# A tail with tokens on partitions: norm, routing lists and gathers of a Mamba and mixture-of-experts kernel rearranged

## The chip, the cores and the metric

One core of one Trainium2 chip. The metric is the device time of one execution, in microseconds. The kernel before has a median of 13483.69 us over three runs (13472.51 to 13488.46). Its engines are named as in the profile: PE (TensorE matmul), PEld (its weight loads), DVE (VectorE), ACT (ScalarE), POOL (GpSimd), SP (SyncE, which here issues most transfers).

## What is computed

16 images of 224x224x3 and 16 texts of 128 tokens are made into 16 sequences of L = 324 tokens of width 192 (196 patches and 128 text tokens). T = 5184 tokens pass a layer norm, 16 Mamba layers, a final RMS norm with a weight, a residual, and a mixture of experts:

```python
h = patches(x) @ W + b;  h = concat([h, txt], axis=1)            # (16, 324, 192)
h = h + rmsnorm(mamba_16_layers(layernorm(h)), final_norm_w)
n = layernorm(h)
scores = sigmoid(n @ gate_weight.T)                               # 16 experts
topk_score, topk_ids = top_k(scores.T, 648)                       # 648 tokens for each expert
out = (silu(n[topk_ids] @ Wg) * (n[topk_ids] @ Wu)) @ Wd * topk_score
h = h + scatter_add(out) + silu(n @ Ws_g) * (n @ Ws_u) @ Ws_d     # shared expert, width 384
```

## The kernel before

The program is a row of blocks; each engine has its own list of instructions in a block, and the next block begins when all engines have come to the end of theirs.

**embed_and_norm** (L94). Patches are multiplied into `x_T` (channels on 96 partitions, two halves). SP loads one chunk of patches at a time into two buffers (L180) and stores `x_T` of two images to `h_rows` in HBM once ACT has evicted them (L176). PE turns each image to tokens on 108 partitions, DVE measures mean and variance (L222, L226), ACT makes the root (`root`, L290 to L295), DVE writes the normalised rows into `x_R` (L233).

**run_layers**. 16 layers; not touched. POOL's products (L986, L995) and DVE's scans (L924) fill it. It leaves the stream in `x_R`, tokens on partitions: 108 partitions, 576 columns an image.

**scores_and_norm** (L1294). Four groups of four images. For each image ACT squares the row with a sum (L1418), takes log and exp for the root (two table loads a group, L1460 and L1467), scales into `sc_x` (L1433); PE turns it to channels on partitions (`flip`, L1368); DVE multiplies by the final weight and adds the residual loaded from `h_rows` into `x_T` (L1494). PE sums over partitions by a matrix of ones (L1376), DVE centres (L1500), ACT squares (L1439), PE sums again (L1382), ACT makes the root (L1444, L1449), DVE normalises into `nrm` (L1505), PE multiplies with the gate's weights (L1391), ACT and DVE make the sigmoid (L1453, L1510, L1512). At the end the scores are turned so that a partition holds 648 tokens of one expert (L1410, L1484).

**shared_and_choice** (L1531). 48 steps, one for each image and third of the hidden width, with three more to drain. PE: gate and up (L1605), and three steps later the down product of one 108-token piece (L1619), to which it adds twice the stream (L1616), and the turn of `nrm` back to tokens (L1622). ACT: tanh (L1663) and the eviction of both (L1671 to L1673). DVE: the gated pair (L1697, L1702). SP stores `n_rows` (the normalised tokens, for the gathers) and `out`. Into the steps a chain for the top 648 is threaded: in steps 0 to 29 one bit of the threshold each (`try_bit` L1706 and L1709, the count over partitions on PE L1627, `keep_bit` L1714 to L1718), then in steps 30 to 44 the chores that give each token its position in its expert's list.

**place_tokens** (L1799). For each expert DVE makes two factors, `put` (L1828, five products) and `at_lo` (L1833, a comparison), with NH = 3 buffers each, and PE multiplies them in 48 bf16 matmuls of 30 columns (L1849). At the end ACT copies the lists (L1857), DVE sums, ACT writes `index` (L1859). Beside it SP loads the weights of the first two experts into the room of `x_R` (L1875).

**experts** (L1881). POOL gathers 6 x 108 tokens of an expert (L1935, two buffers) and scatters the results with an add (L1945); PE turns the gathered tokens (L1965), multiplies gate and up (L1981 to L1985) and down (L1993).

Of the kernel before, what the change touches and what calls it, by code (L numbers as in the profile page):

```python
# [15 lines left out]
B = 16  # L16
# [29 lines left out]
CH = 8  # L46
# [47 lines left out]
def embed_and_norm(nc, cst, x_T, x_R, h_rows, ins, raw_tables):  # L94
# [33 lines left out]
    with ExitStack() as ctx:  # L128
# [14 lines left out]
        rs = [sb(f"tok_rs{i}", [TS, TPL]) for i in range(2)]  # L143

# [4 lines left out]
        s_st = sem("s_tok_store")  # L149
# [14 lines left out]
        with nc.Block() as block:  # L164
            @block.sync
            def _(sp):
# [4 lines left out]
                kept = h_rows.rearrange("p (c t) -> p c t", c=2)  # L171

                def store(i):
                    at = slice(2 * (i - N_EDGE) * L, 2 * (i - N_EDGE + 1) * L)
                    sp.wait_ge(s_ev, 2 * (i + 1))
                    sp.dma_start(kept[:, :, at], x_T[:, :, at]).then_inc(s_st, 16)  # L176

                for i, (r, c, at, n, image) in enumerate(chunks):
# [6 lines left out]
                    if i == N_EDGE + 1:  # L185
                        sp.wait_ge(s_txt, 32)
                    if i >= N_EDGE + 2:
                        store(i - 2)
                store(N_EDGE + B // 2 - 2)
                store(N_EDGE + B // 2 - 1)  # L190
                sp.wait_ge(s_st, 16 * (B // 2))
# [85 lines left out]
            def _(act):  # L277
# [1011 lines left out]
NH = 3  # L1289
# [4 lines left out]
def scores_and_norm(nc, cst, x_R, x_T, nrm, h_rows, ins, keep):  # L1294

    ident, ones96, s_tok, s_exp, const = cst["ident"], cst["ones96"], keep["s_tok"], keep["s_exp"], keep["loads"]
    with ExitStack() as ctx:
# [6 lines left out]
        fw = sb("fw", [HC, 2])  # L1304
        w_gate = sb("w_gate", [HC, 2, E_N])
        sc_x = [sb(f"f_scx{i}", [TS, TPL, H]) for i in range(GS)]
        ss_x = [sb(f"f_ssx{i}", [TS, TPL]) for i in range(GS)]
        sq_n = [sb(f"f_sqn{i}", [HC, 2, L]) for i in range(2)]
        rs_x = [sb(f"f_rsx{i}", [TS, TPL]) for i in range(GS)]
        rs_n = [sb(f"f_rsn{i}", [HC, L]) for i in range(GS)]  # L1310
        res = [sb(f"f_res{i}", [HC, 2, L]) for i in range(RES)]
# [5 lines left out]
        s_sqx, s_ssx, s_lnx, s_rsx = sem("f_sqx_done"), sem("f_ssx"), sem("f_lnx"), sem("f_rsx_done")  # L1317
        s_scaled, s_stream, s_sum, s_cen = sem("f_scaled"), sem("f_stream"), sem("f_sum"), sem("f_cen")
        s_flip = sem("f_flip")
        s_sqn, s_ssn, s_lnn, s_rsn = sem("f_sqn_done"), sem("f_ssn"), sem("f_lnn"), sem("f_rsn_done")  # L1320
        s_nrm, s_gate, s_ge, s_sig = sem("f_nrm"), sem("f_gate"), sem("f_ge"), sem("f_sig")
        s_tr, s_cp = sem("f_tr"), sem("f_cp")

        def tokens(b):
            return slice(b * L, b * L + L)

        def total(b):
            return ps[0:HC, b % 4, 0:L]

        def flipped(b, c):  # L1330
            return ps[0:HC, 4 + 2 * (b % 2) + c, 0:L]

        def of_x(b, c):
            return x_R[:, b * ROW + c * H:b * ROW + (c + 1) * H]

        def logits(b):
            return ps[0:TS, b % 4, 0:TPL * E_N].rearrange("p (s e) -> p s e", s=TPL)
# [9 lines left out]
        with nc.Block() as block:  # L1347
            @block.sync
            def _(sp):
                sp.dma_start(fw[:, :], ins["fw"]).then_inc(s_w, 16)  # L1350
                sp.dma_start(w_gate[:, :, :].rearrange("p a b -> p (a b)"), ins["w_gate"]).then_inc(s_w, 16)
                for b in range(B):
                    wait(sp, s_stream, 2 * (b - RES) + 2)
                    sp.dma_start(res[b % RES][:, :, :], h_rows.rearrange("p (c t) -> p c t", c=2)[:, :, tokens(b)]
                                 ).then_inc(s_h[b % RES], 16)
                    if b == RES - 1:
                        for dst, src in const:
                            sp.dma_start(dst, src).then_inc(s_const, 16)
                sp.wait_ge(s_const, 16 * len(const))

            @block.tensor
            def _(pe):
                def flip(b):
                    pe.wait_ge(s_scaled, b + 1)
                    wait(pe, s_stream, 2 * (b - 2) + 2)
                    for c in range(2):
                        for s in range(TPL):
                            mm = pe.transpose(flipped(b, c)[:, s * TS:(s + 1) * TS], sc_x[b % GS][:, s, c * HC:(c + 1) * HC],  # L1368
                                              ident[0:TS, 0:TS])
                        mm.then_inc(s_flip, 1)  # L1370

                def sum_stream(b):
                    wait(pe, s_ge, b - 3)
                    pe.wait_ge(s_stream, 2 * b + 2)
                    for c in range(2):
                        mm = pe.matmul(total(b), ones96[:, :], x_T[:, c, tokens(b)], start=(c == 0), stop=(c == 1))  # L1376
# [823 lines left out]
```

## Time and profile before

| | us |
|---|---|
| median of three runs | 13483.69 |
| the profiled execution's own time | 13473.85 |
| its span, first to last instruction | 13472.1 |
| busy in the span: PE, DVE, ACT, POOL | 12055.9, 12559.0, 11225.6, 12295.6 |
| embedding | from 0 to about 145 |
| layers | to about 12442 |
| scores_and_norm | 12442 to 12586 |
| shared_and_choice | 12587 to 12776 |
| place_tokens | 12776 to 12858 |
| experts | 12858 to 13472 |

The mean granted PE clock is 0.979 of full speed. PE is busy 89% of the span, DVE 93%, POOL 91%, ACT 83%; these are averages over stages of very different kind, and the change lies mostly in the last 1030 us, so stages have to be read apart.

### The profile page before, as it was taken

The page shows a single profiled execution, that of the slowest core. Times are in us where ns is not written, and L with a number is a line of the kernel's source. Part 1 is how long each engine was busy: PE and PEld are TensorE (multiplying, and loading weights), DVE is VectorE, ACT ScalarE, POOL GpSimd, SP SyncE. Part 2 cuts the span into 40 slices and gives each one's busy share as a digit, 9 for nine tenths or more (in the row PEclk, how much of TensorE's full clock was granted, in tenths as well). Part 3 has the DMA queues.
Part 4 walks back from the last instruction along what each step waited for, and adds up shares of the span by engine and source line. Part 5 has one row for each costly group of instructions (what it writes and reads, how often), then busy time and mean ns, then how long its engine had stood idle before and what let it go on. Part 6 is the DMA issues. An engine that isn't in the chain of part 4 may idle for free. (4 is left out here: it accounts for less than half of the span.)

```text
span 13472.1 us, 200925 instructions
## 1 busy us (share of the span) xinstructions
PE 12055.9 (89%) x53560; PEld 6552.2 (49%) x53560; DVE 12559.0 (93%) x7301; ACT 11225.6 (83%) x23472; POOL 12295.6 (91%) x3794
## 2 busy tenths in 40 slices
PE   7888899898989888988988888888898998898899
PEld 5444444444444444444444444444444444444776
DVE  4999999999999999999999999999999999999543
ACT  4988888898888989898998989898988989898311
POOL 3999999999999999999999999999999999999033
PEclk8999999999999999999999999999999999999889
DMA  4555555555555555555555555555555555555122
GB/s 131 161 168 160 167 162 162 167 166 168 163 167 160 165 161 162 166 162 167 163 173 161 169 162 159 166 162 166 161 166 162 165 164 168 165 166 164 43 61 69
DMA packets 794048, 2095.45 MB, mean 156 GB/s; under 512 B 97637, under 2 KB 382501, under 8 KB 791841
## 3 DMA queue, kind: packets, MB, share of 16 engines
q1 hardware_dynamic: 697360, 1689.33, 36.1%
q0 software_dynamic: 95808, 403.86, 15.3%
q8 instruction: 50, 0.82, 0.0%
q10 hardware_dynamic: 720, 0.55, 0.0%
q14 instruction: 110, 0.89, 0.0%
HBM read 1419.42 MB, written 288.73 MB: 127 GB/s over the span
## 5 line engine op out<-in xcount | busy, mean ns | idle before, releaser
L986 POOL TENSOR_TENSOR dbu<-dtu_rep,b_rep 128x1944 f32<-128x1944 f32 x2055 | 9328.6, 4778 | 72.3 <-DMA dtu_rep<-dtu_rows 72.3
L924 DVE TENSOR_TENSOR_SCAN h<-ps,dbu 128x972 f32<-128x972 f32 x4105 | 8668.5, 2160 | 174.9 <-POOL dbu L986 125.1
L702 ACT ACTIVATE ps<-dt_rep,A_cur 128x323 f32<-128x323 f32 x12315 | 5874.4, 520 | 825.9 <-DVE h L924 775.3
L519 PE MATMUL ps<-h,fold 128*32 128x486 f32 x16408 | 3785.8, 582 | 357.9 <-DVE h L932 246.3
L932 DVE TENSOR_TENSOR h<-h,ps 128x1944 f32<-128x1944 f32 (+1 forms) x1795 | 3336.3, 1870 | 52.3 <-PE ps L506 25.6
L995 POOL TENSOR_TENSOR h<-h,c_rep 128x972 f32<-128x972 f32 (+1 forms) x769 | 2712.4, 3527 | 1.7 <-DVE h L924 1.2
L519 PEld LDWEIGHTS ps<-h,fold 128*32 128x32 f32 x16408 | 783.7, 110 | 2331.6 <-issue 1628.9
L603 PE MATMUL ps<-u_raw,w_cv 128*128 128x162 f32 (+7 forms) x8256 | 1800.8, 371 | 2.6 <-ACT terms L746 1.3
L603 PEld LDWEIGHTS ps<-u_raw,w_cv 128*128 128x128 f32 x8256 | 1358.5, 190 | 547.5 <-issue 206.2
L552 PE MATMUL ps<-x_norm,w_z 96*128 96x324 f32 (+1 forms) x4128 | 1053.8, 401 | 279.9 <-ACT x_norm L792 238.0
L590 PE MATMUL ps<-x_norm,w_u 96*128 96x324 f32 (+1 forms) x4144 | 994.7, 383 | 232.0 <-ACT x_R L733 228.3
L552 PEld LDWEIGHTS ps<-x_norm,w_z 96*128 96x128 f32 x4128 | 702.6, 200 | 783.2 <-ACT x_norm L792 459.7
L590 PEld LDWEIGHTS ps<-x_norm,w_u 96*128 96x128 f32 x4144 | 668.2, 191 | 652.0 <-issue 499.3
L506 PE MATMUL ps<-xp_rows,sel_c 16*128 16x324 f32 x2052 | 841.8, 490 | 0.1
L568 PE MATMUL ps<-w_o,z_act 128*108 128x192 f32 x4608 | 833.5, 326 | 0.0
L568 PEld LDWEIGHTS ps<-w_o,z_act 128*108 128x108 f32 x4608 | 757.8, 173 | 76.5
L1017 POOL TENSOR_TENSOR terms<-sums,u_act 128x972 f32<-128x972 f32 x258 | 734.2, 2846 | 3.6 <-DMA sums<-sums 3.6
L621 PE MATMUL ps<-xp_rows,w_dt 128*128 128x162 f32 (+1 forms) x2064 | 561.2, 394 | 162.5 <-ACT xp_rows L799 160.2
L621 PEld LDWEIGHTS ps<-xp_rows,w_dt 128*128 128x128 f32 x2064 | 322.4, 189 | 542.5 <-ACT xp_rows L799 293.1
L564 PE MATMUL ps<-x_R,ident 108*108 x1024 | 374.3, 447 | 224.4 <-ACT x_norm L792 192.8
L506 PEld LDWEIGHTS ps<-xp_rows,sel_c 16*128 16x128 f32 x2052 | 303.8, 185 | 426.1 <-issue 219.3
L1935 POOL DMA_INDIRECT e_rows<-n_rows,index x96 | 96.6, 1006 | 451.0 <-issue 451.0
(189 smaller groups left out, 11801.6 us busy)
## 6 DMA issues: line engine op xcount, KB each, us to landing
dt_rep<-dt_rows SPq DMA_DIRECT2D x1028, 486.0 KB, 5.2
dtu_rep<-dtu_rows SPq DMA_DIRECT2D x1028, 486.0 KB, 5.2
sums<-terms POOLq DMA_DIRECT2D x258, 972.0 KB, 6.7
b_rep<-b_rows SPq DMA_DIRECT2D x1030, 162.0 KB, 3.5
sums<-sums POOLq DMA_DIRECT2D x258, 486.0 KB, 4.7
dt_rows<-sums SPq DMA_DIRECT2D x258, 486.0 KB, 2.9
dtu_rows<-terms SPq DMA_DIRECT2D x258, 486.0 KB, 3.2
c_rep<-b_rows SPq DMA_DIRECT2D x771, 162.0 KB, 5.5
```

The lines of the kernel that those rows point to most:

```text
L506: pe.matmul(c_ps, sel_c[64:80, q, :], xp_rows[par][64:80, :], start=True, stop=True).then_inc(s_cbc, 1)
L519: mm = pe.matmul(y_ps[32 * r:32 * r + 32, half, :], fold[:, :], flat(h, step)[:, half * YW:(half + 1) * YW], start=(s < NR), stop=(s == la ...
L552: mm = pe.matmul(pj[:, lo:hi], w_z[:, c, it * 128:it * 128 + 128], x_norm[par][:, c, t:t + hi - lo], start=(c == 0), stop=(c == 1))
L568: mm = pe.matmul(pj[0:TS, at:at + H], z_act[par][:, it, chunk(c)], w_o[:, it, :], start=False, stop=(c == first + n - 1 and it == IT - 1))
L590: mm = pe.matmul(pj[:, lo:hi], w_u[:, c, it * 128:it * 128 + 128], x_norm[par][:, c, t:t + hi - lo], start=(c == 0), stop=(c == 1))
L603: mm = pe.matmul(pj[:, lo + skip:hi], w_cv[:, it * KC + KC - 1 - back, :], u_raw[:, it * L + t + skip - back:it * L + t + hi - lo - back], ...
L621: mm = pe.matmul(pj[:, lo:hi], w_dt[:, it * 128:it * 128 + 128], xp_rows[par][:, t:t + hi - lo], start=True, stop=True)
L702: ins = act.activation(decay[s % 2][:, it * L + 1:(it + 1) * L], dt_rep[:, s % NR, it, 1:L], ACT.Exp, scale=A_cur[:, it * N + s:it * N + s ...
L924: dve.tensor_tensor_scan(flat(h, s), decay[s % 2], flat(dbu, s), 0.0, ALU.mult, ALU.add).then_inc(s_scan, 1)
L932: dve.tensor_tensor(steps(h, s, n)[:, mine, :], steps(h, s, n)[:, mine, :], each(c_ps, n)[:, mine, :], ALU.mult).then_inc(s_prod, 1)
L986: pool.tensor_tensor(steps(dbu, s, 2), steps(dtu_rep, r, 2), each(b_rep[:, q, :], 2), ALU.mult).then_inc(s_dbu, 1)
L995: pool.tensor_tensor(steps(h, s, n)[:, mine, :], steps(h, s, n)[:, mine, :], each(c_rep[:, at, :], n)[:, mine, :], ALU.mult).then_inc(s_pp ...
```

## The change

Seven parts. (1) `h_rows` holds the embedding by tokens: in `root` ACT copies the turned image from PSUM to `h_tok`, and SP stores each image after that copy. (2) The final norm, the residual and the second layer norm are done with tokens on partitions: squares on ACT, scaling by root and weight on DVE, the residual on POOL, bn statistics and normalising on DVE; PE turns the normalised rows once, ACT evicts them to `nrm`. (3) `n_rows` is stored from there. (4) The stream stays in `x_R`; the shared expert's down product is evicted on DVE, which adds the stream. (5) Two bits of the threshold in one step, in steps 0 to 14; the chores follow in steps 15 to 29. (6) The lists are made in steps 30 to 46 of the same block, with two buffers for each factor, both on DVE as before; SP loads the first experts' weights after image 11. (7) POOL issues the gathers of experts 0 and 1 at the end of this block, not at the start of the next.

```diff
 # embed_and_norm
-                def store(i):
-                    at = slice(2 * (i - N_EDGE) * L, 2 * (i - N_EDGE + 1) * L)
-                    sp.wait_ge(s_ev, 2 * (i + 1))
-                    sp.dma_start(kept[:, :, at], x_T[:, :, at]).then_inc(s_st, 16)
+                def store(b):
+                    sp.wait_ge(s_kept, b + 1)
+                    sp.dma_start(h_rows[:, b * ROW:(b + 1) * ROW], h_tok[b % 2][:, :, :].rearrange("p c d -> p (c d)")
+                                 ).then_inc(s_st[b % 2], 16)
...
                 def root(b):
                     act.wait_ge(s_mom, b + 1)
                     wait(act, s_nrm, b - 1)
+                    wait(act, s_st[b % 2], 16 * (b // 2))
+                    act.copy(h_tok[b % 2][:, 0:2, :].rearrange("p c d -> p (c d)"), turned[:, 2 * (b % 2), 0:2 * H])
+                    act.copy(h_tok[b % 2][:, 2, :], turned[:, 2 * (b % 2) + 1, 0:H]).then_inc(s_kept, 1)
 # scores_and_norm, all new
+                def store(b):
+                    sp.wait_ge(s_nrm, b + 1)
+                    rows = n_rows[b * L:(b + 1) * L, :].rearrange("(s p) d -> p s d", p=TS)
+                    sp.dma_start(rows[:, :, 0:H], n_tok[b % GS][:, :, :]).then_inc(s_st[b % GS], 16)
+                    sp.dma_start(rows[:, :, H:256], n_tok[b % GS][:, :, 128:H]).then_inc(s_st[b % GS], 16)
...
+                for b in range(B):
+                    pool.wait_ge(s_scaled, b + 1)
+                    pool.wait_ge(s_h[b % RES], 16 * (b // RES + 1))
+                    pool.tensor_tensor(row(b), row(b), res[b % RES][:, :], ALU.add).then_inc(s_stream, 1)
...
+                squares(0)
+                for k in range(N_G + 3):
+                    act.preload_act_table_set(LOG_SET)
+                    if k < N_G:
+                        log_x(k)
+                    if 2 <= k < N_G + 2:
+                        log_n(k - 2)
+                    act.preload_act_table_set(MAIN_SET)
+                    if k < N_G:
+                        root_x(k)
+                    if 2 <= k < N_G + 2:
+                        root_n(k - 2)
+                    if k + 1 < N_G:
+                        squares(k + 1)
+                    if 2 <= k < N_G + 2:
+                        for b in range(GS * (k - 2), GS * (k - 1)):
+                            evict(b)
+                            if b > GS * (k - 2):
+                                exp_gate(b - 1)
+                        exp_gate(GS * (k - 1) - 1)
...
+                def scale(b):
+                    dve.wait_ge(s_rsx, b // GS + 1)
+                    for c in range(TPL):
+                        at = b * TPL + c
+                        ins = dve.scalar_tensor_tensor(out=piece(b, c), in0=piece(b, c), scalar=rs_x[:, at:at + 1],
+                                                       in1=fw[:, :], op0=ALU.mult, op1=ALU.mult)
+                    ins.then_inc(s_scaled, 1)
...
+                for k in range(N_G + 2):
+                    if k < N_G:
+                        for b in range(GS * k, GS * (k + 1)):
+                            scale(b)
+                            if b > GS * k:
+                                measure(b - 1)
+                        measure(GS * (k + 1) - 1)
+                    if 1 <= k <= N_G:
+                        for b in range(GS * (k - 1), GS * k):
+                            normalise(b)
+                    if k > 1:
+                        sigmoid(k - 2)
 # the shared block
-                    for c in range(2):
-                        pe.matmul(p_down[k % 2][:, c * HC:(c + 1) * HC], x_T[:, c, at:at + TS], two[:, :],
-                                  start=(c == 0), stop=False)
...
-                    for c in range(2):
-                        mm = pe.transpose(p_n[k % 2][:, c * HC:(c + 1) * HC], nrm[:, c, at:at + TS], ident[0:HC, 0:HC])
...
                 for k in range(STEPS + 3):
                     if k < STEPS:
                         gate_up(k)
+                    if k < HALF:
+                        count_above(2 * k)
                     chore(k)
                     if k >= 3:
                         down(k - 3)
+                    if k < HALF:
+                        count_above(2 * k + 1)
+                    if 0 <= k - FIRST - 1 < E_N:
+                        place(k - FIRST - 1)
...
                 for k in range(STEPS + 4):
-                    if k < ITER:
-                        try_bit(k)
+                    if k < HALF:
+                        try_bit(2 * k)
                     if 1 <= k <= STEPS:
                         gated(k - 1)
+                    if k < HALF:
+                        keep_bit(2 * k)
+                        try_bit(2 * k + 1)
+                    if k >= 4:
+                        evict(k - 4)
+                    if k < HALF:
+                        keep_bit(2 * k + 1)
                     chore(k)
...
+            @block.gpsimd
+            def _(pool):
+                pool.wait_ge(s_ix, 2)
                 for e in range(2):
-                    load_expert(sp, ins, held, e)
+                    gather(pool, n_rows, index, held, e)
```

In the new block HALF = 15 and FIRST = 30; `chore(k)` of DVE calls `spread(k - FIRST)` for the 16 steps from FIRST, which makes `at_lo` and `put` of one expert by the same instructions as L1828 and L1833; `place(e)` holds the 48 matmuls of L1849. `measure` and `normalise` of the scores block are as in the embedding (L222 to L233), on SBUF rows.

## Rows read from the trace of the kernel before

**Rows 1.** Busy time by stretch, the four stages of the tail: us, engines, granted clock, DMA.

```profile
12442.00:12586.00 144.00, 98.52 (x428) 77.25 (x429) 50.77 (x94) 82.01 (x254) 0.00 (x0) 0.64 0.16 38
12587.00:12776.00 189.00, 185.19 (x1025) 151.79 (x1023) 104.19 (x302) 54.68 (x196) 0.00 (x0) 1.00 0.16 49
12776.00:12858.00 82.00, 74.48 (x768) 72.83 (x768) 75.08 (x98) 0.56 (x1) 0.00 (x0) 0.50 0.12 46
12858.00:13472.00 614.00, 574.06 (x2880) 411.86 (x2880) 220.86 (x483) 112.21 (x289) 249.17 (x192) 0.98 0.29 71
```

**Rows 2.** Instructions in order of time (start, us, engine) in the embedding, and its transfers.

```profile
80.32 0.59 SPq L180 DMA_DIRECT2D patch_in<-in_patches  x1
...
82.10 0.30 ACT L293 ACTIVATE tok_rs<-tok_moments,eps 108x3 f32<-108x3 f32 x1 [1.27 <-DVE tok_moments L226]
...
84.70 0.50 ACT L306 ACTIVATE x_first<-tok_acc,tok_bias 96x288 f32<-96x288 f32 x1 [2.07 <-PE tok_acc L267]
...
patch_in<-in_patches SPq DMA_DIRECT2D x8, 864.0 KB, 6.2
```

**Rows 3.** Instructions in order of time, scores stage and start of the shared expert.

```profile
12442.61 0.36 ACT L1418 ACTIVATE f_scx<-x_R 108x192 f32<-108x192 f32 x1 [13.54 <-PEq L1206]
...
12446.92 1.28 ACT L1460 ACT_TABLE_LOAD   x1
...
12569.96 8.80 PE L1391 MATMUL f_ps<-w_gate,nrm 96*108 96x16 f32 x48 [4.50 <-DVE nrm L1505]
...
12582.87 2.50 PE L1605 MATMUL g_ps<-nrm,ws_g 96*128 96x324 f32 x4 [0.74 <-PEq L1347]
```

**Rows 4.** Instructions in order of time, DVE in a search step of the shared expert.

```profile
12599.11 0.16 DVE L1714 SCALAR_TENSOR_TENSOR c_step<-g_ps,c_bit 128x1 int32<-128x1 f32 x1 [1.78 <-PE g_ps L1627]
...
12600.57 0.48 DVE L1697 SCALAR_TENSOR_TENSOR f_gated<-f_tanh,g_ps 128x324 f32<-128x324 f32 x1
```

**Rows 5.** Groups by line and form, POOL, whole span: busy us, mean ns, idle before.

```profile
L986 POOL TENSOR_TENSOR dbu<-dtu_rep,b_rep 128x1944 f32<-128x1944 f32 x2055 | 9328.6, 4778 | 72.3 <-DMA dtu_rep<-dtu_rows 72.3
L995 POOL TENSOR_TENSOR h<-h,c_rep 128x972 f32<-128x972 f32 x513 | 1463.1, 2852 | 0.0
```

**Rows 6.** Instructions in order of time, PE through one step without chores.

```profile
12760.03 1.28 PE L1605 MATMUL g_ps<-nrm,ws_g 96*128 96x324 f32 x4
...
12762.23 0.53 PE L1616 MATMUL g_ps<-two,x_T 96*108 96x96 f32 x4
...
12762.60 1.15 PE L1619 MATMUL g_ps<-ws_d,f_act 128*108 128x192 f32 x6
...
12763.59 0.33 PE L1622 MATMUL g_ps<-ident,nrm 96*108 96x96 f32 x2
...
12763.76 1.28 PE L1605 MATMUL g_ps<-nrm,ws_g 96*128 96x324 f32 x4
```

**Rows 7.** Busy time by stretch, thirteen steps with chores.

```profile
12701.40:12751.20 49.80, 49.80 (x274) 40.55 (x274) 27.50 (x46) 14.98 (x54) 0.00 (x0) 1.00 0.19 57
```

**Rows 8.** Instructions in order of time, place_tokens.

```profile
12782.25 1.99 DVE L1828 TENSOR_TENSOR p_put<-c_athi,c_vals 108x288 bf16<-108x288 bf16 x5
...
12782.39 17.82 PE L1849 MATMUL p_ps<-p_put,p_lo 108*108 108x30 bf16 x183 [9.84 <-DVE p_lo L1833]
...
12786.92 1.99 DVE L1828 TENSOR_TENSOR p_put<-c_athi,c_vals 108x288 bf16<-108x288 bf16 x5
```

**Rows 9.** Instructions in order of time, from the index to the first expert.

```profile
12858.06 0.27 ACT L1859 CAST index<-p_number 108x96 uint32<-108x96 f32 x1 [0.39 <-DVE p_number L1838]
...
12861.16 1.02 POOL L1935 DMA_INDIRECT e_rows<-n_rows,index  x1 [0.30 <-issue]
...
12869.21 3.08 PE L1965 MATMUL e_ps<-ident,e_rows 108*128 108x108 f32 x12 [12.14 <-DMA e_rows<-n_rows,index]
```

**Rows 10.** Busy time by stretch, columns as in the first group (PE, PEld, DVE, ACT, POOL, clock).

```profile
52.00:60.00 8.00, 8.00 (x52) 8.00 (x52) 0.00 (x0) 0.85 (x3) 0.00 (x0) 0.50 0.43 97
184.00:192.00 8.00, 4.78 (x18) 3.31 (x19) 0.00 (x0) 5.35 (x8) 0.00 (x0) 0.84 0.00 0
```

More of the change, by code:

```diff
@@ L143, in embed_and_norm @@
         rs = [sb(f"tok_rs{i}", [TS, TPL]) for i in range(2)]
+        h_tok = [sb(f"tok_h{i}", [TS, TPL, H]) for i in range(2)]
         s_w = [sem(f"s_tokw{q}") for q in range(4)]
@@ L1451, in exp_gate, with root_n, evict @@
+                def root_n(g):
+                    act.wait_ge(s_lnn, g + 1)
+                    act.activation(group(rs_n, g), group(rs_n, g), ACT.Exp, scale=-0.5).then_inc(s_rsn, 1)
+                def evict(b):
+                    for half in range(2):
+                        act.wait_ge(s_turn, 2 * b + half + 1)
+                        act.copy(nrm[:, half, b * L:(b + 1) * L], turned(b, half)).then_inc(s_ev, 1)
                 def exp_gate(b):
@@ L1565, in shared_and_choice @@
         hi = sb("c_hi", [TS, E_N, TPC, CH], F16)
+        at_lo = [sb(f"p_lo{i}", [TS, J2, TS, 2], BF16) for i in range(NH)]
+        put = [sb(f"p_put{i}", [TS, J2, SL, 5, 2], BF16) for i in range(NH)]
+        lists = sb("p_lists", [TS, E_N * SL, 5])
+        number_of = sb("p_number", [TS, E_N * SL])
+        pair = sb("p_pair", [TS, E_N * SL])
         ps = ctx.enter_context(nc.psum_tensor("g_ps", [128, 8, BANK], F32))
@@ L1779, in chore @@
                         assert n[0] == LO
[L1780 removed]
+                    elif k == HALF + 14:
                         dve.wait_ge(s_tc, 3)
@@ L1867, in expert_weights, with gather @@
         "d": [room[:, 2 * GUW + i * DW:2 * GUW + (i + 1) * DW].rearrange("p (f h) -> p f h", f=EF) for i in range(2)],
-        "here": [sem(f"e_w{i}") for i in range(2)],
+        "here": [sem(f"e_w{i}") for i in range(2)], "row": [sem(f"e_row{i}") for i in range(2)],
     }
+def gather(pool, n_rows, index, held, e):
+    for t in range(SL):
+        at = e * SL + t
+        pool.indirect_dma_start(out=held["rows"][e % 2][:, t, :], out_offset=None, in_=n_rows,
+                                in_offset=bass.IndirectOffsetOnAxis(ap=index[:, at:at + 1], axis=0)
+                                ).then_inc(held["row"][e % 2], 16)
 def load_expert(eng, ins, held, e):
@@ L1891, in experts @@
         w_gu, w_d, s_w = held["gu"], held["d"], held["here"]
-        rows = [sb(f"e_rows{i}", [TS, SL, 256]) for i in range(2)]
+        rows, s_row = held["rows"], held["row"]
         x_e = [sb(f"e_x{i}", [128, 2, CAP]) for i in range(2)]
@@ L1930, in _ @@
             def _(pool):
-                def gather(e):
-                    wait(pool, s_tr, SL * (e - 1))
-                    for t in range(SL):
-                        at = e * SL + t
-                        pool.indirect_dma_start(out=rows[e % 2][:, t, :], out_offset=None, in_=n_rows,
-                                                in_offset=bass.IndirectOffsetOnAxis(ap=index[:, at:at + 1], axis=0)
-                                                ).then_inc(s_row[e % 2], 16)
                 def scatter(e):
@@ L1953, in _ @@
                     if e + 2 < E_N:
-                        gather(e + 2)
+                        pool.wait_ge(s_tr, SL * (e + 1))
+                        gather(pool, n_rows, index, held, e + 2)
                 pool.wait_ge(s_add, 16 * SL * E_N)
@@ L2101, in program @@
                 (keep["w_d"][:, :, :].rearrange(flat), ins["ws_d"]), (keep["iota"][:, :, :].rearrange(flat), ins["iota"]))
-            scores_and_norm(nc, cst, x_R, x_T, nrm, h_rows, ins, keep)
-            shared_and_choice(nc, cst, x_T, nrm, ins, n_rows, out, keep)
-            place_tokens(nc, keep, index, weight, ins, held)
-        experts(nc, cst, ins, n_rows, index, weight, out, held)
+            scores_and_norm(nc, cst, x_R, nrm, h_rows, n_rows, ins, keep)
+            held["rows"] = [keep_sb(f"e_rows{i}", [TS, SL, 256]) for i in range(2)]
+            shared_and_lists(nc, cst, x_R, nrm, ins, n_rows, out, keep, index, weight, held)
+            experts(nc, cst, ins, n_rows, index, weight, out, held)
 def halves(w):
```

446 lines of the change are left out of this document (188 added, 258 removed).

## The prediction

> **What bounds the kernel now.** I read the stages first (busy time by stretch), then the chain that ended last, then the order of instructions in one step of each tail stage. Before 12442 us lie the embedding and 16 layers, of which the change touches only the embedding. The tail is four stages [rows 1]: scores 144 us, shared expert 189, token lists 82, experts 614. The reader is to see four limits. In the scores stage nobody is full: PE has 98 of 144 us, at a granted clock of 0.64, ACT 82, VectorE 51; it is a relay of four groups, each handed from ACT to PE to VectorE and back. In the shared expert PE has 185 of 189 us at clock 1.00: the stage is PE's. In the list stage VectorE (75 of 82) and PE (74, at clock 0.50) run side by side. The experts are PE's (574 of 614) and their code doesn't change. So the change can only win in the first three.
>
> **Embedding.** ACT gets two copies per image, of 384 and 192 columns; an eviction of 288 takes 0.50 [rows 2], so 0.8 to 1.0. In the steady part ACT ends its root 0.5 us after 82.10 and evicts again at 84.70 [rows 2], so they are covered. The store is now behind them: SP waits for the image's copy before the next patch load, which moves from 80.32 [rows 2] to about 83.5 (measuring starts with 1.27 us of idle ACT, then 0.8 of copies and two issues of 0.6). The load takes 6.2 us [rows 2] and lands at 89.7; the chunk that needs it starts at about 89.3 (halves of a chunk are 4.38 apart, 84.70 after 80.32). Late by 0 to 0.5 us in each of six chunks: 1.5. The last store leaves behind the last image's copy, no longer behind its eviction, and its 243 KB (the load's 6.2 us are for 864) land perhaps 3 us later, half of it after the block's other work: 1.5, an estimate. **Embedding +3** (bounds 0 and +8).
>
> **Scores, tokens on partitions.** Removed: the turn of x before the residual, both sums over partitions on PE, the squares of the second norm, and ACT's scaling. Added: scaling and bn statistics on VectorE, the residual add on POOL, one turn of the normalised rows, ACT's copies out of PSUM, and 32 stores on SP. Prices: squares of one group 4.3 us (12 from 12442.61 to 12446.92), a table load 1.28, PE at 0.183 us an instruction (48 in 8.80) [rows 3], so 1.1 for the six turns of an image and 1.1 for its gate. Measuring costs 1.27 [rows 2]. Scaling: three instructions of 192 columns; one of 324 takes 0.48 [rows 4] and its share by columns is 0.29, I take 0.32, so 0.95 an image. Normalising likewise 0.8, a sigmoid group 1.6 (an estimate, five such pieces). POOL's add of 576 columns lies between 1.7 (its share of 2.85 us for 972 [rows 5]) and 2.85; I take 2.0, since part of the 2.85 is fixed.
>
> The relay: VectorE scales image b, measures b-1 after POOL's add; with 0.95, 2.0 and 1.27 one group of four takes 11.0, normalising 3.2, sigmoid 1.6. From the stage's start, in us: ACT squares to 4.3, root to 8; VectorE group 0 to 19, group 1 to 30, then normalises group 0 (its root came at 23.6) to 33; PE turns and gates that group 31 to 40, ACT's exp ends 40.6 and only then can it root group 1 (44.3); VectorE has group 2 to 44.3, normalises 1 to 47.6, sigmoid to 49.2, group 3 to 60.2, normalises 2 to 63.4; PE 61 to 70; ACT 70.6 to 74 for the last root; normalise 77, PE to 84, sigmoid 86, turn and copies 88.5; 90 with handovers. Before it was 140.3 (12442.61 to 12582.87, the first shared matmul [rows 3]). **Scores -50** (bounds -60 and -25). SP's stores hide: each tile has a group's time. POOL is idle otherwise.
>
> A rule speaks against part of this. POOL's products run through the layers with 72 us of idle in all [rows 5] beside VectorE's scans, but each scan has one operand in PSUM. The Trainium skill (SBUF — State Buffer, Who interferes with whom) says that a VectorE instruction with two SBUF inputs and a GpSimd one that reads SBUF exclude each other, and the new scaling is such. By it scaling and adding go one after the other, some 3.0 an image in place of 2.7: the stage would be 94 to 98 and the gain some -45. No row here shows it.
>
> **Shared expert, search part.** A PE step was [rows 6] gate and up 2.20 (12760.03 to 12762.23), residual product 0.37, down 0.99, turn of the norm 0.17: 3.73 in all. The residual product and the turn go: 3.19. Two bits a step add 0.42 of counting on PE, but put two searches into VectorE's step: keep and try together 1.54 (from 12599.11 to the gated pair at 12600.57, and the wait behind it), of which I count 0.45 and 1.09, gated pair 1.01, eviction [rows 4]. From a count's arrival: keep 0.45, try 1.54, gated 2.55, count there at 2.6 (PE's gate and up), keep 3.05, try 4.14, eviction beneath the way through PE (0.74: handover, load, matmul), 4.88. So **4.9 a step, 15 steps, 75 with the cold start**, where two old steps took 7.9. PE waits for VectorE, 1.0 us a step. The eviction on VectorE (192 columns, under the 0.48 of 324) I price at 0.42; ACT's two other copies vanish with n_rows, now written earlier.
>
> **List work, steps 15 to 29.** Thirteen such steps took 49.8 with VectorE at 27.5 [rows 7]; with evictions VectorE needs 33. PE keeps the step: 3.73 becomes 3.19, with the 0.1 of extras 3.3; three or four steps stretch under two chores of VectorE: **51**.
>
> **Lists, steps 30 to 45.** One expert's factors take VectorE 4.67 (five products and a comparison, begun at 12782.25, the next ones at 12786.92 [rows 8]); with 1.01 and 0.42 the step is 6.1. PE has 3.19 + placing: 183 matmuls in 17.82 us [rows 8] is 0.097 at clock 0.50, so 4.67 an expert; at 1.00 half of it, 2.3 to 3.0. PE is nearly full too (every third step its down waits for this step's gated pair), so 6.3: **101** at the high clock. Only two `put` and `at_lo` buffers are no stall: placing e-2 ends before e begins.
>
> **Tail of the block.** From the last factors: placing 2.5, gate and up 2.2 with its tanh 0.5, then list copy, sum and index (0.27 [rows 9]), 1.5 with handovers, an estimate: index at 6.7. POOL issues twelve gathers at 1.3 us each (1.02 and 0.30 of issue [rows 9]) inside this block, and the block can't close before: 22.3, 23 with the boundary. The early gathers so hide the landing, not the issue; the remaining steps, the last store, and both experts' weights lie beneath. Before, PE began 10.9 us after the index (12869.21 [rows 9]).
>
> Sum at the high clock: 75 + 51 + 101 + 23 = 250, against 286.3 (12582.87 to 12869.21): -36.
>
> **The clock.** In 52 to 60 us PE is busy 8.00 of 8.00 with matmuls of 16 columns and is granted 0.50; in 184 to 192, busy 4.78 of 8, it falls from 1.00 [rows 10]; placing held 0.50 with PE busy 74 of 82 us [rows 1]. [...] The new list steps are 3.2 us of dense matmuls, 2.5 of placing (30 columns each) and a pause. I expect the clock to change level within these steps: one that starts low takes 4.4 + about 1.5 + 2.8 = 8.7, one that stays high 6.3. With a little over half of them low the mean is 7.7: +22 over 16 steps. For the search steps (busy 3.6 of 4.9) I add 5. **Shared, lists and gathers -36 + 27 = -9.**
>
> Sum: 3 - 50 - 9 = **-56**. The profiled execution took 13473.85 (span 13472.1): 13417.9. It lies 9.8 under the median of the three runs shown (13483.69), so as a median **13427.7**. A measurement here can tell about 0.2%, 27 us, from no change.
>
> **Rivals.**
> *The clock holds.* The pauses are short, under 1.1 us, and the whole run has a mean of 0.979 with PE busy 89%. Against it stand rows 10. Sum 3 - 50 - 36 = -83: 13400.7. The Trainium skill (TensorE: Matmul & The Clock Gate, Why this matters for your kernels) asks only that long idle gaps be avoided, and by that rule this rival would win.
> *The clock stays low, so slower.* In each search and list step PE then paces: search 4.4 + 2.0 + counts and waits = 7.2 in place of 4.9, lists 6.4 + 4.67 = 11.1 in place of 6.3. That is 15 x 2.3 + 16 x 4.8 = +111, with the ramp some +115: -83 + 115 = +32, 13515.7. It decides if more than seven tenths of these steps run low. For it: placing never rose before. Against: a slow PE runs its dense part without a pause, and the shared stage has 1.00 from 12587 on [rows 1], after a low start.
> *The relay gives half.* If the adds cost 2.85 and the handovers more, the scores win 25, and late patch loads cost 8: 8 - 25 - 9 = -26: 13457.7, no change by my bound. That is also where it ends if VectorE's small row instructions cost their full 0.48.
>
> **How the numbers follow.** Forecast 0.48 (own range -75 to -35), clock holds 0.30, relay half 0.13, clock low 0.09. The range starts at 13384 (high clock, scores at -60, embedding at 0: -96, and a few us of smaller terms) and ends at 13488, past the relay case; it leaves out most of the last rival. Faster by over 0.2%: nearly all of the first two and a third of the relay, 0.80; same 0.12; slower 0.08.
>
> **What would show it.** Scores stage near 90 us, all at clock 0.50; six list steps at 6.3 or 8.7 and their granted clock between 0.6 and 0.9; search steps of 4.9; POOL's twelve issues closing the block, PE's first turn of expert 0 some 16 us after the index; the embedding longer by 3. Wrong if the list steps all show one level, if POOL's adds run beyond 2.85, or if the block closes before POOL's issues end.

## The result, and the profile of the changed kernel

The changed kernel takes **13667.7 us** as the median of four runs (13651.6 to 13675.8); the kernel before takes 13478.1 beside it (13464.4 to 13488.5). The ratio is 1.014, its 95% interval 1.0122 to 1.0157: slower by 190 us, where 56 less was forecast. The value lies outside the range and has the other sign.

The profiled execution took 13675.76 us (span 13673.7; before 13472.1). So 201.6 us of span have to be found. I cut both spans at the same events: first scan of the layers, last scan, first square of the scores, first matmul of the shared expert, first turn of expert 0, end.

| stretch | before | after | difference | forecast |
|---|---|---|---|---|
| start to the first scan (embedding) | 227.8 | 232.9 | +5.0 | +3 |
| first to last scan (layers) | 12203.5 | 12474.9 | **+271.4** | 0 |
| scores, to the first shared matmul | 140.3 | 98.9 | -41.4 | -50 |
| shared expert and lists, to expert 0 | 286.3 | 249.3 | -37.0 | -9 |
| experts, to the end | 602.9 | 606.5 | +3.6 | 0 |

The tail won 75 us, more than forecast. The loss lies in the layers, which the diff does not touch. The views of busy time by stretch show them: the kernel before first, then the changed one (columns as in [rows 1]).

```profile
227.80:12431.30 12203.50, 10957.77 (x47671) 5715.12 (x47671) 12057.52 (x6156) 10902.51 (x22570) 12031.26 (x3593) 0.99 0.54 164
```

```profile
232.90:12707.80 12474.90, 10976.50 (x47673) 5692.36 (x47675) 12080.50 (x6156) 10884.45 (x22570) 12035.84 (x3593) 0.99 0.53 161
```

Nearly the same counts of instructions, the same busy time on PE, VectorE, ACT and POOL within 0.2%, the same clock: all engines merely wait longer. Who waits for what is in the view of ACT's waits (waited for: us in total, times, longest). Kernel before:

```profile
ACT ps L702 <- DVE h L924: 775.3, 1404, 4.0
ACT e_tanh L2016 <- PE e_ps L1985: 448.7, 96, 15.3
```

Changed kernel:

```profile
ACT ps L705 <- DVE h L927: 761.4, 1239, 2.5
...
ACT u_raw L742 <- issue: 209.9, 127, 2.4
...
ACT ps L705 <- issue: 174.8, 121, 3.3
```

Two waits are new. They happen 127 and 121 times, once in each of the loop's 128 iterations (an iteration is two units of work, some 94 us), and "issue" says that nothing the profile shows released them. In order of time around a loop's top, ACT in the kernel before and then in the changed one:

```profile
4253.33 1.14 ACT L783 ACTIVATE scaled<-x_R,rstd 108x192 f32 x3
4254.69 1.44 ACT L702 ACTIVATE ps<-dt_rep,A_cur 128x323 f32<-128x323 f32 x3 [0.22 <-DVE h L924]
4256.32 0.57 ACT L739 COPY u_raw<-ps 128x486 f32<-128x486 f32 x1 [0.19 <-PE ps L590]
```

```profile
4330.25 1.15 ACT L786 ACTIVATE scaled<-x_R,rstd 108x192 f32 x3
4332.95 1.44 ACT L705 ACTIVATE ps<-dt_rep,A_cur 128x323 f32<-128x323 f32 x3 [1.55 <-issue]
4335.95 0.56 ACT L742 COPY u_raw<-ps 128x486 f32<-128x486 f32 x1 [1.56 <-issue]
```

From the three scalings to the copy of u_raw it was 3.0 us and is now 5.7. One more view differs, the page's DMA queues (packets, MB, share). The queue that brings instructions, before and after:

```profile
q14 instruction: 110, 0.89, 0.0%
```

```profile
q14 instruction: 743, 6.09, 0.1%
```

That is 633 packets of 8 KB more, 4.9 per iteration. The records of ACT between one loop branch and the next are 289 instructions in both kernels; ahead of the first loop branch stand 567 of them before and 599 after. The difference of 32 is what the change adds ahead of the layers on ACT: two copies for each of 16 images.

**Theory A.** ACT's loop body has to be fetched again in every iteration, because the shift by 32 moved it over one more boundary between fetched blocks. The Trainium skill (Runtime: NRT & Kernel Launch, Instruction fetch mechanics) states that most engines hold two blocks of 256 instructions, that they are filled in sequence, and that a taken branch out of these two forces a fetch. By that rule 289 instructions lie in two blocks from most starting places and in three from 289 - 257 = 32 of 256. **Rival B** is that the copies' data are to blame (new buffers, a DRAM tensor, more DMA); **rival A2** that any added length costs.

### The profile page after: what moved, and what is told of

It is laid out like the page before. It is cut to its first block and busy times, and to the rows that moved or that the text cites. A ratio compares the mean times of both kernels' runs of the same rounds, so it can differ in the third digit from the quotient of the medians.

```text
span 13673.7 us, 200095 instructions
## 1 busy us (share of the span) xinstructions
PE 11993.0 (88%) x53144; PEld 6458.2 (47%) x53144; DVE 12604.7 (92%) x7461; ACT 11161.8 (82%) x23283; POOL 12323.3 (90%) x3810
## 5 line engine op out<-in xcount | busy, mean ns | idle before, releaser
L998 POOL TENSOR_TENSOR h<-h,c_rep 128x972 f32<-128x972 f32 (+1 forms) x769 | 2637.5, 3430 | 173.3 <-DVE h L927 172.5
L555 PE MATMUL ps<-x_norm,w_z 96*128 96x324 f32 (+1 forms) x4128 | 1018.2, 391 | 271.9 <-ACT x_norm L795 227.6
L1008 POOL DMA_DIRECT2D sums<-terms x258 | 226.4, 878 | 404.1 <-ACT sums L839 377.3
L617 PE MATMUL ps<-u_act,w_x 128*128 128x324 f32 x1548 | 490.2, 453 | 23.3 <-ACT u_act L757 17.8
```

The source lines that it names most:

```text
L555: mm = pe.matmul(pj[:, lo:hi], w_z[:, c, it * 128:it * 128 + 128], x_norm[par][:, c, t:t + hi - lo], start=(c == 0), stop=(c == 1))
L998: pool.tensor_tensor(steps(h, s, n)[:, mine, :], steps(h, s, n)[:, mine, :], each(c_rep[:, at, :], n)[:, mine, :], ALU.mult).then_inc(s_pp ...
```

## The experiments

**1 to 4: instructions without data, data without instructions.** e1 puts 32 semaphore increments that nobody waits for on ScalarE, ahead of the embedding of the kernel before; e2 puts 64; e4 puts 32 into the changed kernel:

```
                 act.dma_start(cst["ident"][:, :], ins["ident"]).then_inc(s_cst, 16)
+                for _ in range(32):
+                    act.sem_inc(s_pad, 1)
```

e3 leaves the copies and their stores but takes them from ScalarE:

```
-                    act.copy(h_tok[b % 2][:, 0:2, :]..., turned[:, 2 * (b % 2), 0:2 * H])
-                    act.copy(h_tok[b % 2][:, 2, :], turned[:, 2 * (b % 2) + 1, 0:H]).then_inc(s_kept, 1)
...
                 def normalise(b):
                     dve.wait_ge(s_mom, b + 1)
+                    wait(dve, s_st[b % 2], 16 * (b // 2))
+                    dve.tensor_copy(h_tok[b % 2][:, 0:2, :]..., turned[:, 2 * (b % 2), 0:2 * H])
+                    dve.tensor_copy(h_tok[b % 2][:, 2, :], turned[:, 2 * (b % 2) + 1, 0:H]).then_inc(s_kept, 1)
                     dve.wait_ge(s_rs, b + 1)
```

> The kernel before with 32 semaphore increments (no data, a semaphore that nobody waits for) ahead of everything else on ScalarE in the embedding, as many instructions as the two copies an image add there. Theory A (the place of ScalarE's instructions: the layers' loop has 289 recorded instructions on ScalarE an iteration, and shifted by 32 it has to be fetched anew in each of the 128 iterations): the layers take about 271 us more, the time is about 13750, and the instruction queue moves some 740 packets instead of 110. Rival B (the copies' data: the new buffers, the DRAM copy of the rows, their DMA traffic): nothing changes, 13478 within 40 us, 110 packets.

> The kernel before with 64 such increments. Theory A, if instructions are fetched in blocks of 256 (16 KB), so that 289 of them lie in two blocks for 7 of 8 places and in three for the eighth: the place is past the bad ones again and the time is about 13480, 110 packets. Rival A2 (ScalarE's program is only longer than something, and any added length costs): 13750 or more, at least 740 packets. Rival B: 13480.

> The changed kernel with the two copies an image of the embedding on VectorE instead of ScalarE: the same buffers, rows and stores, but ScalarE's program ahead of the layers is as long as in the kernel before. Theory A: the layers lose the 271 us again, about 13400 (13667.7 less 271, plus up to 10 for the embedding, where VectorE has more to do), and the instruction queue is back to some 110 packets. Rival B (data and buffers): about 13668, the queue as in the changed kernel.

> The changed kernel with 32 increments on ScalarE ahead of its embedding. Theory A with blocks of 256: the loop starts 64 instructions later than in the kernel before, lies in two blocks again, and the time is about 13397 (13667.7 less 271), 110 packets. Rival A2 (added length costs): 13668 or more. Rival B: 13668.

| kernel | instructions ahead on ACT | time us | layers us | queue 14 packets |
|---|---|---|---|---|
| before, a run beside | +0 | 13474.5 | 12203.5 | 110 |
| e1 before, 32 increments | +32 | **13746.9** | 12475.5 | 744 |
| e2 before, 64 increments | +64 | 13467.8 | 12199.0 | 109 |
| changed | +32 | 13667.7 | 12474.9 | 743 |
| e3 changed, copies on VectorE | +0 | 13429.4 | 12188.3 | 109 |
| e4 changed, 32 increments | +64 | **13399.6** | 12199.8 | 108 |

The layers' column and the packets of "before" are from its profile above. The kernels named e, f and h ran once each. In all ten profiles of this document in which queue 14 moved some 110 packets the layers took between 12188.3 and 12216.0 us, so a difference of 272 is far outside their scatter. Thirty-two instructions that do nothing cost 272 us; thirty-two more give them back. The copies' data cost nothing in the layers (e3). Theory A holds so far; B and A2 fall. In e4 ACT's waits no longer hold either line on "issue":

```profile
ACT ps L708 <- DVE h L930: 778.7, 1420, 3.8
...
ACT u_raw L745 <- PE ps L596: 67.3, 237, 2.7
```

e3 missed 13400 by 29: its layers took 11.5 less than e4's, but its first scan came at 277.7, e4's at 233.8. SyncE's transfers in order of time (start, us) show why: store and patch load share its queue, the store waits for a copy that VectorE now makes only in the next image's turn, and each load stands behind it.

```profile
94.45 13.29 SPq L175 DMA_DIRECT2D h_rows<-tok_h  x2
107.79 0.57 SPq L180 DMA_DIRECT2D patch_in<-in_patches  x1
111.83 13.28 SPq L175 DMA_DIRECT2D h_rows<-tok_h  x2
125.16 0.57 SPq L180 DMA_DIRECT2D patch_in<-in_patches  x1
```

**5 to 7: is it blocks of 256?** The same edit in the kernel before, with 288, 16 and 48.

> The kernel before with 288 increments on ScalarE ahead of its embedding, 256 more than the 32 that made it 272 us slower. Theory A (blocks of 256 instructions): the loop lies over three blocks again, 13750 plus the time of the added increments (some 15 at most), and some 740 packets in the instruction queue. Rival A3 (32 hit something else of its own, and 64 shows that any longer shift is harmless): about 13470 to 13490 and 110 packets.

> The kernel before with 16 increments on ScalarE. Theory A, worked through: a body of 289 instructions lies over three blocks of 256 at 289 - 257 = 32 of 256 starting places. Shift 32 is bad, 0 and 64 are good, so the bad shifts are an unbroken run of about 32 that holds 32: of the shifts 16 and 48 exactly one is bad (about 13745, some 740 packets) and the other good (about 13470, 110 packets). Rival (a threshold or an effect that grows): both bad, both good, or a time between.

> The kernel before with 48 increments on ScalarE. As for 16: by theory A the opposite of what the shift of 16 shows, 13745 or 13470, and nothing between.

| added | packets | layers us | time us |
|---|---|---|---|
| 288 | 746 | 12451.0 | 13735.2 |
| 16 | 745 | 12331.8 | **13602.6** |
| 48 | 109 | 12216.0 | 13486.9 |

288 does what 32 did, as a period of 256 demands, and with that rule of the Trainium skill the trace agrees. The six shifts alone don't prove 256: a period of 128 or 64 would give the same six answers, and the shift that would tell (160, bad by 128 and harmless by 256) was not run. Of 16 and 48 exactly one is bad by the packets, as worked out. But the bad one has a time between, which I had given to the rival: the place decides whether blocks are fetched, yet not what the fetch costs. The waits of 16 say how; one of the two is left:

```profile
ACT ps L705 <- DVE h L927: 793.1, 1341, 3.6
...
ACT ps L705 <- issue: 173.5, 120, 3.3
```

The first wait stands at the loop's top, behind the branch, in all four bad kernels. The second comes at the next block's start: with shifts of 32 and 288 (and in the changed kernel) 9 instructions after the loop's branch; with 16 it should come 16 later, at 25, and there ACT is 0.4 us late at most; the likely reason, not tried, is that VectorE's scans make it wait in between anyway. The trace's records of queue 14 bear the places out. In the changed kernel an iteration's five packets leave 0.9, 4.3, 7.3, 47.6 and 93.9 us after the branch (medians), and the 9th, 137th and 265th instruction behind it start at 5.7, 47.3 and 93.2; with a shift of 16 the third packet leaves at 9.8, and the 25th instruction starts at 9.5. So the third to fifth packet stand near places that lie 128 instructions apart, and the third moves with the shift. By that count the kernel before has its bad places from shift 9 to 40 (an estimate from the position of the wait): it stands nine instructions from the cliff.

**8: expert 1's gathers behind the boundary.** All further kernels have e4 as base (13399.6).

```
-                for e in range(2):
-                    gather(pool, n_rows, index, held, e)
+                gather(pool, n_rows, index, held, 0)
...
+                gather(pool, n_rows, index, held, 1)
                 for e in range(E_N):
                     scatter(e)
```

> The changed kernel with the 32 increments (13399.6), and only the six gathers of expert 0 in the shared expert's block; those of expert 1 are issued first thing in the experts' block. Theory (POOL's twelve issues close the block): PE's first turn comes about 8 us earlier after the index, at 10 to 11 us in place of 18.4, and the time is about 13392. Rival (the block waits for the last store of the outputs, or the turns wait for the gathers to land): 2 us or less.

In the changed kernel, order of time on POOL and PE:

```profile
13049.16 1.09 POOL L1877 DMA_INDIRECT e_rows<-n_rows,index  x1 [269.53 <-DVE weight L1836]
...
13063.52 0.98 POOL L1877 DMA_INDIRECT e_rows<-n_rows,index  x1 [0.30 <-issue]
...
13067.22 0.95 PE L1965 MATMUL e_ps<-ident,e_rows 108*128 108x108 f32 x4 [14.23 <-PEq L1600]
```

In f1:

```profile
12779.16 1.09 POOL L1879 DMA_INDIRECT e_rows<-n_rows,index  x1 [266.80 <-DVE weight L1839]
...
12785.77 0.99 POOL L1879 DMA_INDIRECT e_rows<-n_rows,index  x1 [0.30 <-issue]
...
12789.44 3.05 PE L1968 MATMUL e_ps<-ident,e_rows 108*128 108x108 f32 x12 [4.76 <-PEq L1603]
```

From the first gather to PE 18.1 us and 10.3: the way got 7.8 shorter, as expected. PE now begins 10.9 us after the index is written, as in the kernel before: the early gathers win nothing over it. The single time (13396.9) shows 2.6, since the layers of that run took 7.6 longer than e4's; a stage's time tells what a total can't here.

**9: two SBUF inputs on VectorE.**

```
-                                                       in1=fw[:, :], op0=ALU.mult, op1=ALU.mult)
+                                                       in1=fw_ps, op0=ALU.mult, op1=ALU.mult)
...
+                act.copy(fw_ps, fw[:, :]).then_inc(s_fw, 1)
```

(fw_ps is a bank of PSUM of its own; the logits use three banks in place of four.)

> The same base, with the scaling's row of factors read from a PSUM bank (copied there once by ScalarE) and not from SBUF, so that a scaling on VectorE has one SBUF input. In the base each add of POOL (1.40 us) and the scalings exclude each other: an image takes 2.35 us, which is 1.40 plus three scalings at 0.33, and 15 scalings that meet an add last 0.75 us on average in place of 0.41. Theory (two SBUF inputs on VectorE exclude POOL): no scaling over 0.5 us, an image every 2.1, the scores stage 3 to 6 us shorter. Rival (the first scaling of an image is long for another reason, as its semaphore): the same 2.35 and the same long scalings; the stage unchanged, or longer by the copy of 0.5.

VectorE and POOL in the base's form, here from the changed kernel:

```profile
12727.87 1.88 DVE L1489 SCALAR_TENSOR_TENSOR x_R<-x_R,f_rsx,fw 108x192 f32<-108x192 f32 x2
```

```profile
12727.71 1.51 POOL L1419 TENSOR_TENSOR x_R<-x_R,f_res 108x576 f32<-108x576 f32 x1 [13.59 <-DVE x_R L1489]
12729.83 1.40 POOL L1419 TENSOR_TENSOR x_R<-x_R,f_res 108x576 f32<-108x576 f32 x1 [0.62 <-DVE x_R L1489]
12732.18 1.40 POOL L1419 TENSOR_TENSOR x_R<-x_R,f_res 108x576 f32<-108x576 f32 x1 [0.95 <-DVE x_R L1489]
12734.53 1.40 POOL L1419 TENSOR_TENSOR x_R<-x_R,f_res 108x576 f32<-108x576 f32 x1 [0.95 <-DVE x_R L1489]
```

A scaling that begins while an add runs lasts, ten times of thirteen, until 0.2 us after it (up to 1.56 us in place of 0.41), and the later adds of a group follow each other at 2.35. The third group is the exception: its first add lasts 2.17 us, and two scalings that begin within it take 0.42 and end before it. There the add is the longer one, by 0.77, about two scalings. Groups by line of the scores stage, changed kernel and f2:

```profile
L1489 DVE SCALAR_TENSOR_TENSOR x_R<-x_R,f_rsx,fw 108x192 f32<-108x192 f32 x48 | 21.7, 512 | 18.8 <-ACT f_rsx L1438 18.8
```

```profile
L1496 DVE SCALAR_TENSOR_TENSOR x_R<-x_R,f_rsx,f_ps 108x192 f32<-108x192 f32 x48 | 16.3, 401 | 21.2 <-ACT f_rsx L1443 21.2
```

None of the 48 is over 0.42 us now, though 20 of them begin while an add runs, and all 16 adds take 1.40: the exclusion is shown. From the first to the last add of a group it is 5.8 us in place of 6.8 (the last two are 2.09 apart, in place of 2.35). The stage gained 2.1 us and lost 2.4 ahead of its first square, where ScalarE now waits for the row and copies it: nothing on balance, for the relay through PE sets most of the stage. What made f2 6.8 us slower is elsewhere: sixteen list steps, whose code is the base's, took 104.8 in place of 93.7, at clock 0.84 in place of 0.97 (rows at the end of this section), and an embedding, layers and experts that were each 2 to 3 us shorter made up for a part.

**10: PE kept busy in the scores stage.**

```
+                def warm(n):
+                    for _ in range(n):
+                        pe.matmul(ps[:, 2, 0:128], ident[:, :], ident[:, :], start=True, stop=True)
```

(140 ahead of the first turn, 16 ahead of each further group, 8 behind the last gates.)

> The same base, with products of the identity with itself (128 columns, results not read) on PE where it idles in the scores stage: 140 of them in the 38.7 us before its first turn, 16 ahead of each further group of four images, 8 behind the last gates. The base has clock 0.50 through the whole stage, and the first five steps of the shared expert at 6.97 us in place of 4.42. Theory W (the clock fell for idleness alone and stays up when PE is kept busy): 1.00 throughout, a group's turns and gates in 7 us in place of 12.84, the stage some 12 to 18 us shorter and the first five steps of the shared expert 12 shorter. Rival (the gates' products of 16 columns bring it down by themselves, as I argued of rows 10): 1.00 up to the first group and 0.50 from within it, the stage within 3 us of the base and the shared steps as they were.

The scores stage from its first group's turns on to its end, f3 and then e4, which has no such products:

```profile
12495.80:12552.90 57.10, 55.53 (x409) 54.16 (x407) 32.99 (x109) 28.90 (x67) 9.30 (x7) 0.73 0.32 86
```

```profile
12474.60:12543.80 69.20, 52.68 (x295) 51.95 (x295) 38.04 (x125) 30.63 (x67) 12.03 (x8) 0.50 0.32 88
```

Neither theory is right. The clock goes from 0.50 to 1.00 soon after the 140 products begin, and stays there until they end. Then it falls within each of the four groups, while PE goes almost without a pause through turns (108 columns) and gates (16), and is back at 1.00 before the filling ahead of the next group ends; from the first turn on it is 0.73 on average with PE busy 55.5 of 57.1 us. Turns and gates were not tried apart. A group's turns and gates take 7.8 to 9.4 us in place of 12.8, and the stage from the first turn on is 12.1 shorter. But the 140 products ran too long: the first turn waits for them and comes 36.0 us after the stage's start, in e4 29.7. So the stage as a whole is 5.8 us shorter. Of the shared expert's first steps only the first was at the high clock (4.43 us), with the next two at 5.54 and 6.97; the base has three at 6.97, not the five that I had written. The whole run took 13407.8, 8.3 more than e4: its layers were 12.5 longer and its sixteen list steps 6.7.

**11, 12: five runs each.** g1 is the program of f1, g2 adds the filling of f3.

> The changed kernel with 32 increments on ScalarE ahead of the embedding and expert 1's gathers in the experts' block, timed. By the stages of the single looks: the layers as in the kernel before, the tail 75 us shorter by the change and 7.8 by the split, the embedding 5 longer: 13478 - 78 = 13400, ratio 0.994 (0.993 to 0.996). Rival (single looks were lucky): within 0.2% of the kernel before.

> The same with the products that keep PE busy in the scores stage. They took 5.7 us off that stage in a single look, 2.5 net off the shared expert's first steps, and the clock changed level in part of the list steps, which cost 9: if that belongs to them, 13400 within 3; if it is chance, 13392, ratio 0.9935.

g1: 13398.4 us, ratio to the kernel before 0.994 (0.9927 to 0.9954). g2: **13387.8 us, ratio 0.9934 (0.9921 to 0.9948)**, with 13478.9 for the kernel before beside both. Both are faster than either kernel, by 0.6 and 0.7%; g2's lead of 10.6 over g1 lies within what the two intervals leave open, though its scores stage again is 5.9 shorter. On the shared expert's first sixteen steps the filling won nothing here (73.8 us in both).

The clock in the list steps comes out both ways. The sixteen list steps of e4, f2 and g1:

```profile
12671.30:12764.90 93.60, 91.92 (x945) 78.53 (x944) 91.77 (x144) 7.01 (x17) 0.00 (x0) 0.97 0.15 54
```

```profile
12667.30:12772.00 104.70, 104.70 (x946) 86.39 (x945) 92.59 (x144) 7.05 (x16) 0.00 (x0) 0.84 0.14 49
```

```profile
12682.00:12782.40 100.40, 100.40 (x946) 84.14 (x945) 92.29 (x144) 7.09 (x17) 0.00 (x0) 0.88 0.14 50
```

Sixteen steps took 93.7 us in e4, 104.8 in f2 and 100.4 in g1. Held, a step is 5.69; where the level changes, steps of 5.7, 6.8 and 7.9 follow one another in turn, and PE has no pause in them (104.70 of 104.70 us busy in f2). The changed kernel, e3, e4, f1 and g2 held it save for one to three steps; f2, f3 and g1 did not. g1 and f1 are the same program, so the code doesn't decide it. What does was not tried.

## Why the prediction was wrong, point by point

- **The step that failed is the first one: its scope.** I wrote "the change touches only the embedding" of everything ahead of 12442 us. That put the 16 layers at 0 for no other reason than that their code doesn't change, and priced the two copies per image by their time (+3). Their place in ScalarE's program had a price of its own: 2.1 us in each of 128 iterations of a loop behind them, **+271 us** (e1 and e4, as many instructions with no work in them: +272 and -268). No term, no bound and no rival held it. The number of instructions an engine gets ahead of a loop, and the loop's own 289, can be counted in the trace of before. The queue for instructions was on the page with 110 packets; a price for refetching was in no row of it.
- **Embedding +3:** +5.0, within its bounds of 0 and 8.
- **Scores -50:** -41.4, within -60 and -25. The stage of [rows 3] took 98.9 us, not 90. POOL's add was cheaper (1.40 to 1.51 us and once 2.17, forecast 2.0), three scalings and a measurement about as priced; the rest was the relay through PE: at clock 0.50 a group's turns and gates are 12.8 us and 4.5 pass before the next group's, 17.3 a group, where I had counted on less behind the first. The Trainium skill's rule on port sharing (SBUF — State Buffer, Who interferes with whom), by which a VectorE instruction with two SBUF inputs and a GpSimd one that reads SBUF exclude each other, agrees with the trace: one after the other is 1.40 + 3 x 0.33 = 2.4 an image, and 2.35 was measured, 2.09 without it (f2). The stage of 94 to 98 us that I worked out from it comes near 98.9 by luck: f2 took the exclusion away and the stage gained only 2.1.
- **Search, "4.9 a step, 15 steps, 75", and 5 for the clock:** 76.5 from the first tanh to the sixteenth, but of two kinds: four steps of 6.97 at clock 0.50, then eleven of 4.42. The step is shorter than priced at the high clock, and the rival's low step of 7.2 was real at the start. The 4.7 us before the first tanh come on top of the 76.5; I had counted them into the 75.
- **List work, 51:** 48.7 for fifteen steps, at 3.16 to 3.59.
- **Lists, 101, and 22 for the clock:** 93.5, 5.69 a step, with the clock held but for one step of 10.59. I had made VectorE the bound (6.1). PE is: its step is 3.25 of gate, up and down and 2.44 of placing, without a pause. VectorE needs 5.86 a step and falls behind by 0.17 each time, which the two buffers carry. The changed kernel, eight steps at the high clock:

```profile
12990.00:13036.00 46.00, 46.00 (x501) 40.32 (x500) 45.72 (x73) 3.92 (x9) 0.00 (x0) 1.00 0.24 89
```

  Here the likeliest case failed and the rival "the clock holds" was right in the profiled execution: its -36 for the whole stage is -37.0. That this is so close is partly luck, since its terms miss by +6, -2, -8 and +3. From [rows 10] I had expected the level to change within these steps. The runs show a step that goes either way, at 0 or some 7 to 11 us for all of them together and never my 22; the step of 7.7 was too long even for the alternating ones (mean 6.8).
- **Tail of the block, 23:** 25.9, of which POOL's twelve issues close the block as said (the last ends at 13064.5, PE begins at 13067.2). PE began 18.7 us after the index was written ([rows 9] had 10.9), not 16; in f1 10.9.
- **Experts, 0:** +3.6: 4.4 more behind the last scatter's issue, 0.8 less ahead of it. The chain that ended last, of before and of after, ends in these lines, against spans of 13472.1 and 13673.7:

```profile
13465.96 1.57 POOL out_rows L1945
```

```profile
13663.22 1.57 POOL out_rows L1946
```

  4.5 us stood behind it before, 8.9 now (7.4 to 8.9 in every kernel with the changed tail). The difference lies in POOL's closing DRAIN: 2.0 us in the six kernels with the old tail, 6.4 where POOL issues twelve gathers in the shared expert's block, 5.0 where it issues six there (f1, g1, g2). What POOL waits for in it was not tried.

Without the fetches the sum of my terms, -56, stands against 5.0 - 41.4 - 37.0 + 3.6 = -70, and e4 measured -75. The rest of the prediction was thus right in its order of size; its gain was too small mainly by the +27 for the clock, of which the changed kernel paid only a part.

## What to carry to other kernels

An edit ahead of a loop can cost inside the loop though no instruction of the loop changes (here 271 us): count the instructions of each engine's loop body and what stands ahead of it, and look at the instruction queue's packets before and after. If all engines wait more in code that nobody touched, look for waits on "issue" once an iteration, and test with instructions that do nothing; the same padding is the repair. Compare stages, not totals, when an edit wins a few us: here a total moved by 8 us on its own.

## What the runs showed of the hardware that I had not expected

- ScalarE's loop of 289 recorded instructions ran without fetching at shifts of 0, 48 and 64 instructions, and fetched five packets of 8 KB an iteration at 16, 32 and 288. The price was 1.0 to 2.1 us an iteration (128 to 272 us in all): a stall of about 1.5 us behind the loop's branch and, with shifts of 32 and 288, a second one of 1.5 nine instructions later.
- The same program can hold the high TensorE clock through PE's mixed steps in one run (f1, 92.4 us for sixteen) and alternate between the levels in another (g1, 100.4), where PE was busy throughout.
- POOL's add of 576 columns took 1.40 us, and of thirteen VectorE instructions with two SBUF inputs that began during one, ten lasted until 0.2 us after its end; once the add itself was the one held, at 2.17. VectorE's statistics, with one input, ran beside it at 0.34.
- The closing DRAIN of POOL took 2.0, 5.0 and 6.4 us with none, six and twelve of the gathers issued in the block before; why is open.
